# Causal and full attention on one core: score stacks of three bf16 parts against stacks of two 12-bit parts in f32, two heads per stack

### What does this kernel compute?

```python
q = query @ wq + query @ Aq @ Bq * LORA_SCALE      # a1; a2: qkv = x @ w_qkv
k = query @ wk
v = query @ wv + query @ Av @ Bv * LORA_SCALE
q, k = apply_rope(split(q), sin, cos), apply_rope(split(k), sin, cos)      # a1 only
scores = jnp.einsum('bhqd,bhkd->bhqk', q, k) / jnp.sqrt(jnp.float32(dh))
scores = jnp.where(causal[None, None], jnp.float32(-1000000000.0), scores)  # a1 only
attn = jax.nn.softmax(scores, axis=-1)
out = jnp.einsum('bhqk,bhkd->bhqd', attn, v)
```

### What does the change do?

q and k are split into two parts: the high one is the f32 value with its 12 lowest bits cleared by a bitwise and on VectorE, the low one is the rest, by a subtraction on GpSimd. Their four products take 32 partitions, so that with a row for zero or one and two rows for the maximum a stack has 35 rows. Heads 0 and 1 of a group have their stacks from partition 0, heads 2 and 3 from partition 64. Stacks are held as float32r, and the score matmuls read them so. Consecutive score matmuls mostly take turns between the halves. The mask is no longer a matmul: in mx VectorE adds it while it takes the maximum of a diagonal unit (tensor_tensor_reduce), and in a_probs GpSimd sets the masked part of a diagonal block to zero (affine_select), for which the values matmul waits. The rows of ones are set by memset, and the DMA fills of the unused rows go. The maxima are split in two parts before they are turned.

```diff
-PARTS = 3
+PARTS = 2
 STACK = PARTS * PARTS * DH
-FIXED = 64
-MROW = 96
+HALF = 64
+ZROW = STACK
+MROW = ZROW + 1
+SROWS = MROW + PARTS
+HI_BITS = -4096
...
     units = []
     for qc in range(NCH):
-        for j in range(HG):
+        for pr in range(2):
             for qb in range(QPC * qc, QPC * qc + QPC):
                 for ck in range(NCH):
                     w = min(CH, (qb + 1) * P - ck * CH) if causal else CH
                     if w > 0:
-                        units.append((j, qb, ck, w))
+                        units += [(2 * e + pr, qb, ck, w) for e in range(2)]
...
-        m["qs"] = sb("qs", [P, SLOTS, NCH, HG, CH], BF16)
-        m["ks"] = sb("ks", [P, SLOTS, HG, T], BF16)
+        m["qs"] = sb("qs", [P, SLOTS, NCH, HG // 2, CH], F32R)
+        m["ks"] = sb("ks", [P, SLOTS, HG // 2, T], F32R)
         m["vst"] = sb("vst", [P, SLOTS, KB, HG, VW])
-        m["parts_q"] = nc.dram_tensor("parts_q", (PARTS, DH, NCH, B * H, CH), BF16, kind="Internal").ap()
-        m["parts_k"] = nc.dram_tensor("parts_k", (PARTS, DH, B * H, T), BF16, kind="Internal").ap()
+        m["parts_q"] = nc.dram_tensor("parts_q", (PARTS, DH, NCH, B * H, CH), F32, kind="Internal").ap()
+        m["parts_k"] = nc.dram_tensor("parts_k", (PARTS, DH, B * H, T), F32, kind="Internal").ap()
...
-        for n in ("ident", "identb", "mask_kq", "mask_qk"):
+        for n in ("ident", "later"):
             nc.gpsimd.memset(m[n][:], 0.0).then_inc(cleared, 1)
-        pool.wait_ge(cleared, 4)
-        for n in ("ident", "identb"):
-            nc.gpsimd.affine_select(out=m[n][:], in_=m[n][:], compare_op=ALU.not_equal, fill=1.0, base=0,
-                                    pattern=[[-1, P]], channel_multiplier=1).then_inc(squares_set, 1)
-        nc.gpsimd.affine_select(out=m["mask_kq"][:], in_=m["mask_kq"][:], compare_op=ALU.is_ge, fill=MASKED,
-                                base=0, pattern=[[1, P]], channel_multiplier=-1).then_inc(squares_set, 1)
-        nc.gpsimd.affine_select(out=m["mask_qk"][:], in_=m["mask_qk"][:], compare_op=ALU.is_ge, fill=MASKED,
-                                base=0, pattern=[[-1, P]], channel_multiplier=1).then_inc(squares_set, 1)
+        pool.wait_ge(cleared, 2)
+        nc.gpsimd.affine_select(out=m["ident"][:], in_=m["ident"][:], compare_op=ALU.not_equal, fill=1.0, base=0,
+                                pattern=[[-1, P]], channel_multiplier=1).then_inc(squares_set, 1)
+        nc.gpsimd.affine_select(out=m["later"][:, CH - P:CH], in_=m["later"][:, CH - P:CH], compare_op=ALU.is_ge,
+                                fill=MASKED, base=0, pattern=[[-1, P]], channel_multiplier=1).then_inc(squares_set, 1)
...
         nc.gpsimd.memset(m["vst"][:], 0.0).then_inc(cleared, 1)
-        pool.wait_ge(cleared, 5)
-        nc.gpsimd.memset(m["vst"][:, :, :, :, DH:DH + 1], 1.0)
+        pool.wait_ge(cleared, 3)
+        nc.gpsimd.memset(m["vst"][:, :, :, :, DH:DH + 1], 1.0).then_inc(cleared, 1)
+        for e in range(2):
+            pool.wait_ge(cleared, 4 + e)
+            nc.gpsimd.memset(m["qs"][HALF * e + ZROW:HALF * e + ZROW + 1].bitcast(F32), 0.0).then_inc(cleared, 1)
...
-        def fill(to, value):
-            rows = to.shape[0]
-            sp.dma_start(to,
-                         value[0:rows, :].unsqueeze(1).to_broadcast([rows, SLOTS * HG * NCH, CH])
-                         ).then_inc(m["stacks_filled"], 16)
...
-        sp.wait_ge(rope_loaded, 32)
-        sp.wait_ge(fixed_set, 2)
-        fill(m["qs"][FIXED:].rearrange("p s n j c -> p (s n j) c"), nothing)
-        k_rows = m["ks"][:].rearrange("p s j (n c) -> p (s j n) c", c=CH)
-        fill(k_rows[FIXED:MROW], nothing)
-        fill(k_rows[MROW:MROW + PARTS], all_ones)
-        fill(k_rows[MROW + PARTS:], nothing)
...
-        nc.vector.memset(nothing[:], 0.0).then_inc(fixed_set, 1)
-        nc.vector.memset(all_ones[:], 1.0).then_inc(fixed_set, 1)
+        for e in range(2):
+            nc.vector.memset(m["ks"][HALF * e + ZROW:HALF * e + SROWS].bitcast(F32), 1.0).then_inc(m["stacks_filled"], 1)
...
-            def take_rest(n):
-                dve.wait_ge(part1, n + 1)
-                if n >= 2:
-                    dve.wait_ge(part3, n - 1)
-                nc.vector.tensor_tensor(rest[:, n % 2, :], source[n % 2], parts[:, columns(n)[0], 0, columns(n)[1]],
-                                        ALU.subtract).then_inc(rest1, 1)
+            def take_high(n):
+                dve.wait_ge(whole, n + 1)
+                nc.vector.tensor_scalar(parts[:, columns(n)[0], 0, columns(n)[1]].bitcast(I32), source[n % 2].bitcast(I32),
+                                        HI_BITS, None, ALU.bitwise_and).then_inc(part1, 1)
...
-            def second(n):
-                act.wait_ge(rest1, n + 1)
-                which, cols = columns(n)
-                nc.scalar.activation(parts[:, which, 1, cols], rest[:, n % 2, :], ACT.Copy).then_inc(part2, 1)
-            for what, n in plan:
-                if what == "rest":
-                    second(n)
-                    continue
-                act.wait_ge(whole if rope else made, n + 1)
-                which, cols = columns(n)
-                nc.scalar.activation(parts[:, which, 0, cols], source[n % 2], ACT.Copy).then_inc(part1, 1)
+            for n in ns:
+                if not rope:
+                    act.wait_ge(made, n + 1)
+                    if n >= 2:
+                        act.wait_ge(part2, n - 1)
+                    nc.scalar.activation(source[n % 2], bank[n % 2], ACT.Copy).then_inc(whole, 1)
                 if n % 2 == 1:
                     g = n // 2
...
-                pool.wait_ge(part2, n + 1)
+                pool.wait_ge(part1, n + 1)
                 which, cols = columns(n)
-                nc.gpsimd.tensor_tensor(parts[:, which, 2, cols], rest[:, n % 2, :], parts[:, which, 1, cols],
-                                        ALU.subtract).then_inc(part3, 1)
+                nc.gpsimd.tensor_tensor(parts[:, which, 1, cols], source[n % 2], parts[:, which, 0, cols],
+                                        ALU.subtract).then_inc(part2, 1)
...
-    negmax = sb("negmax", [P, SLOTS, NCH, HG * QPC])
-    mrows = sb("mrows", [HG * QPC, SLOTS, NCH, P])
-    mrest = sb("mrest", [HG * QPC, 2, P])
-    zeros = sb("zeros", [HG * QPC, P])
-    mparts = sb("mparts", [HG * QPC, SLOTS, NCH, PARTS, P], BF16)
+    negmax = sb("negmax", [P, SLOTS, NCH, 2, HG * QPC // 2])
+    negparts = sb("negparts", [P, SLOTS, NCH, 2, PARTS, HG * QPC // 2])
+    MP = PARTS * HG * QPC
+    mparts = sb("mparts", [MP, SLOTS, NCH, P])
+    masked_unit = sb("masked_unit", [P, RING, CH]) if causal else None
+    diagonals = [h for h, (qc, kb, _, _) in enumerate(steps) if causal and kb * P >= qc * CH]
+    ND = len(diagonals)
...
             def load(it, slot, start):
-                for p in range(PARTS):
-                    rows = slice(PARTS * DH * p, PARTS * DH * (p + 1))
-                    q_part = m["parts_q"][p, :, :, bass.ds(start, HG), :].rearrange("d c j t -> d c (j t)")
-                    sp.dma_start(qs[rows, slot, :, :, :], q_part.unsqueeze(0).to_broadcast([PARTS, DH, NCH, HG * CH])
+                for e in range(2):
+                    heads = bass.ds(start + 2 * e, 2)
+                    for p in range(PARTS):
+                        rows = slice(HALF * e + PARTS * DH * p, HALF * e + PARTS * DH * (p + 1))
+                        q_part = m["parts_q"][p, :, :, heads, :].rearrange("d c j t -> d c (j t)")
+                        sp.dma_start(qs[rows, slot, :, :, :].bitcast(F32),
+                                     q_part.unsqueeze(0).to_broadcast([PARTS, DH, NCH, 2 * CH])
+                                     ).then_inc(stacks_in[slot], 16)
+                    k_parts = m["parts_k"][:, :, heads, :].rearrange("p d j t -> (p d) (j t)")
+                    sp.dma_start(ks[HALF * e:HALF * e + STACK, slot, :, :].bitcast(F32),
+                                 k_parts.unsqueeze(0).to_broadcast([PARTS, PARTS * DH, 2 * T])
                                  ).then_inc(stacks_in[slot], 16)
-                    k_parts = m["parts_k"][:, :, bass.ds(start, HG), :].rearrange("p d j t -> p d (j t)")
-                    sp.dma_start(ks[rows, slot, :, :], k_parts).then_inc(stacks_in[slot], 16)
             def send_max(it, slot, c):
                 sp.wait_ge(mparts_ready, NCH * it + (c + 1))
-                for p in range(PARTS):
-                    sp.dma_start(qs[MROW + p:MROW + p + 1, slot, c, :, :].rearrange("o j (k q) -> o (j k) q", q=P),
-                                 mparts[:, slot, c, p, :]).then_inc(mrows_in[c], 16)
+                for e in range(2):
+                    sp.dma_start(qs[HALF * e + MROW:HALF * e + SROWS, slot, c, :, :].bitcast(F32),
+                                 mparts[MP // 2 * e:MP // 2 * (e + 1), slot, c, :]).then_inc(mrows_in[c], 16)
             BATCH_STORED = 16 * 2 * PARTS
             projected["store"](sp, 0)
...
-            def split(it, slot, c):
```

(137 more changed lines are left out.)

18 lines of the change are left out of this document (2 added, 16 removed).

### What does the profiler show before the change?

How to read it: one execution, slowest core, us unless ns; L and a number is a source line. 1 busy time by engine, 2 the same in 40 slices (tenths; PEclk the granted TensorE clock), 3 DMA queues, 4 the chain that set the end, 5 groups by cost and what they waited for, 6 DMA issues and landing times. The chain is left out here.

```text
span 934.4 us, 16036 instructions
## 1 busy us (share of the span) xinstructions
PE 793.1 (85%) x4958; PEld 331.7 (35%) x4959; DVE 644.0 (69%) x1365; ACT 471.4 (50%) x588; POOL 179.7 (19%) x336
## 2 busy tenths in 40 slices
PE   5504999998999997559999999899999999970695
PEld 3201344443444434321233333233333332160685
DVE  2904888876878833739888888788888886052364
ACT  1400166564565574320566666566666667920342
POOL 2300102110110201420101010010001011045387
PEclk9955599999999999765899999999999999975798
DMA  7244022102101000250020101010201000462221
GB/s 170 50 110 144 4 52 53 32 22 55 33 21 53 3 1 10 68 144 25 2 52 3 52 1 52 3 52 2 52 2 52 1 1 2 131 180 73 77 88 30
DMA packets 32563, 45.80 MB, mean 49 GB/s; under 512 B 6811, under 2 KB 25388, under 8 KB 31332
## 3 DMA queue, kind: packets, MB, share of 16 engines
q1 hardware_dynamic: 30276, 40.35, 15.9%
q0 software_dynamic: 1600, 3.36, 1.1%
q10 hardware_dynamic: 608, 1.07, 0.5%
HBM read 28.74 MB, written 12.93 MB: 45 GB/s over the span
## 5 line engine op out<-in xcount | busy, mean ns | idle before, releaser
L894 DVE TENSOR_REDUCE a_maxima<-mx 128x1 f32<-128x512 f32 (+3 forms) x896 | 514.0, 627 | 131.7 <-PE mx L750 76.2
L877 ACT ACTIVATE a_probs<-st 128x1024 f32<-128x1024 f32 x448 | 394.4, 931 | 318.3 <-PE st L760 185.1
L747 PE MATMUL mx<-ks,qs 96*128 96x512 bf16 (+3 forms) x896 | 322.8, 389 | 62.0 <-issue 47.9
L760 PE MATMUL st<-qs,ks 128*128 128x512 bf16 (+3 forms) x896 | 253.9, 360 | 1.7 <-ACT a_probs L877 1.5
L777 PE MATMUL po<-a_probs,vst 128*32 128x512 f32 (+3 forms) x1792 | 219.3, 562 | 0.6 <-ACT a_probs L877 0.6
L747 PEld LDWEIGHTS mx<-ks,qs 96*128 96x128 bf16 x896 | 82.0, 99 | 316.0 <-DVE a_maxima L894 207.3
L706 POOL TENSOR_TENSOR a_mparts<-a_mrows,a_zeros 16x128 bf16<-16x128 f32 x32 | 14.2, 444 | 594.4 <-DVEq L910 594.4
L760 PEld LDWEIGHTS st<-qs,ks 128*128 128x128 bf16 x896 | 84.7, 98 | 85.2 <-ACT a_probs L877 21.5
L777 PEld LDWEIGHTS po<-a_probs,vst 128*32 128x32 f32 x1792 | 35.4, 108 | 82.7 <-issue 71.6
L750 PE MATMUL mx<-mask_qk,identb 128*128 128x128 bf16 x256 | 58.3, 237 | 0.0
L763 PE MATMUL st<-mask_kq,identb 128*128 128x128 bf16 x256 | 50.7, 220 | 0.0
(11 more groups left out here) (158 smaller groups left out, 522.6 us busy)
## 6 DMA issues: line engine op xcount, KB each, us to landing
qs<-parts_q SPq DMA_DIRECT2D x48, 192.0 KB
ks<-parts_k SPq DMA_DIRECT2D x48, 192.0 KB
w<-in_L_ffn_w SPq DMA_DIRECT2D x8, 512.0 KB, 7.8
parts_q<-a_probs SPq DMA_DIRECT2D x12, 256.0 KB, 4.8
parts_k<-a_probs SPq DMA_DIRECT2D x12, 256.0 KB, 5.1
slots<-no_token SPq DMA_DIRECT2D x1, 2955.5 KB, 12.1
moe_taken<-slots SPq DMA_DIRECT2D x23, 128.5 KB, 2.2
qs<-nothing SPq DMA_DIRECT2D x1, 1536.0 KB
```

Of the source, the lines that this page charges most:

```text
L747: mm = nc.tensor.matmul(ring[bank][:, 0:w], qs[0:MROW, slot, qb // QPC, j, qb % QPC * P:qb % QPC * P + P], ks[0:MROW, slot, j, ck * CH:ck ...
L760: mm = nc.tensor.matmul(st[pair][:, jj, 0:w], ks[:, slot, j, kb * P:kb * P + P], qs[:, slot, qc, j, q0:CH], start=True, stop=not diagonal)
L877: nc.scalar.activation(probs[:, (2 * h + pair) % PROBS, :, 0:w], st[pair][:, :, 0:w], ACT.Exp).then_inc(exp_done, 1)
L894: nc.vector.tensor_reduce(maxima[:, slot, qb // QPC, QPC * j + qb % QPC, ck:ck + 1], ring[bank][:, 0:w], X, ALU.max).then_inc(ring_read, 1)
```

### How fast was the old version?

| what | before |
| --- | --- |
| time, median of 3 | 937.25 us |
| profiled execution | 934.4 us span |
| TensorE matmul (PE) busy | 793.1 us, 85% |
| TensorE weight loads (PEld) | 331.7 us, 35% |
| VectorE (DVE) | 644.0 us, 69% |
| ScalarE (ACT) | 471.4 us, 50% |
| GpSimd (POOL) | 179.7 us, 19% |
| first and last start of a maximum (L894) | 82.1 us, 786.9 us |
| first and last start of an exponential (L877) | 111.3 us, 816.4 us |

### Did it help?

New time over old: 1.237, so slower.

The changed kernel takes 1181.7 us (median of 4 runs, 1152.9 to 1207.6) against 937.2 us before: slower by a factor of 1.237 (95% interval 1.230 to 1.245). Its runs differ by up to 5% with the share of time that they spend at the low clock (mean clock 0.61 in the two quicker ones, 0.57 and 0.58 in the others); the factor is that of the two quicker ones. The profiled execution took 1163.7 us.

What follows compares the result with a forecast made beforehand. TensorE was taken as the limit of both attentions, VectorE close behind and the limit after the change. Gains of 32 (a2) + 38 (a1) + 6 (projections) = 76 us took 937 to 861 us, range 830 to 905 us.

Steps and rivals of the forecast that it cites:

- strongest counter-case: Score matmuls: halves do not overlap, f32 weight loads stand exposed; about 1011 us; chance of slower 0.08.
- The overlap of the halves: Neighbouring score matmuls in different array halves overlap in pairs, so a step's eight cost roughly half.
- score matmuls in f32 as long as in bf16: Each score matmul was expected to keep about its bf16 duration.
- the other way that was named: f32 weight loads exposed before all 1792 score matmuls, without overlap: 183 us against 109 us removed; chance of slower 0.08.
- The step of a2: In a2 VectorE becomes the limit; at most 0.35 us a step over about 114 steps, 32 us counted.
- 38 us were counted: In a1 VectorE's wait of about 98 us shrinks: 58 us counted, less 20 us of new costs.
- The 76 us that VectorE waited for the mask matmuls: In a1 the maxima waited 76.2 us for the mask matmuls of mx, which the change removes.
- two costs that were counted against the gain: In a1: masked maxima write a tile (10 us), and values wait for GpSimd's masks in diagonal steps (10 us).
- The 109 us of the two mask groups: TensorE time occupied by the mask matmuls of mx and st, which the change removes.
- The start: Shorter split, missing fills and fewer transfers give an estimated 6 us in the two projections.

### Why was the prediction wrong?

The forecast was 861 us, 76 us faster; the kernel became 245 us slower.

**The step that failed: TensorE's clock was taken as given.** The sum priced every matmul at the 2.4 GHz at which the kernel before ran in its attentions, and its strongest counter-case was a missing overlap, not a lower clock. In the changed kernel TensorE was granted 1.2 GHz for 0.93 of a1 and 0.81 of a2 (0.02 of each before), and a step of a2 took 4.16 us there instead of 2.84 us. The two attentions took 235 us longer; nearly nothing else got slower.

**The main cause is the number of rows that the score matmuls name.** They went from 96 and 128 rows to 33 and 35. With only that number raised to 62 and 64, by rows of zeros, the changed kernel took 956.9 us (one run) with a mean clock of 0.84 instead of 0.61: the same instructions, at least 196 us less. The other way round, bf16 stacks of 33 and 35 rows, all in one half so that nothing overlaps, took 1195.3 us with a clock of 0.65. Against that run the kernel before with its masks moved (936.3 us, clock 0.90) differs mainly in its rows, 96 and 128, and in its split into three parts. The f32 type is not needed (1040 us in bf16 with the same halves, clock 0.65), nor the overlap; the moved masks alone leave the clock at 0.90. It is no sharp rule of rows alone: with 72 and 75 rows, one matmul at a time, the kernel before lost only 16 us in its attentions, and with 62 and 64 rows in two halves the clock was high for 0.95 of a2 but only 0.62 of a1, which stays unexplained.

**Busy time doesn't tell this clock.** From 560 to 660 us the changed kernel had TensorE busy for 100.00 of 100 us at a clock of 0.50; with 62 and 64 rows it was busy for 95.28 us of the same stretch at 0.95. The Trainium skill, "TensorE: Matmul & The Clock Gate", section "What's actually happening", has the gate follow how busy TensorE has been recently. Read as the busy share of a profile, that would have kept the clock high here, and the measurement says otherwise: the number of rows that the matmuls name counts as well. More work alone didn't help: with a full-array matmul added before every second score matmul of the maxima, which also cost overlap, it took 1280 to 1465 us at a mean clock of 0.57 to 0.68.

**The overlap of the halves: right; score matmuls in f32 as long as in bf16: only in part.** At 2.4 GHz the scores for the exponentials took 0.39 to 0.40 us in pairs that start together, against 0.38 us before. The Trainium skill, same page, "Part 3: Packing small matmuls — row/col tiling", tells of such concurrent starts, and the trace agrees. But three of the four matmuls of a step whose result VectorE reads (the units) took 0.49 to 0.50 us, with a weight load of 183 ns that starts with them; in bf16 in the same halves they took 0.39 us, with a load of 92 ns. So the other way that was named, f32 weight loads that stand exposed, came true for these. (Its price of 183 us is 185 us by its own rows, 1792 loads at 103 ns more each.)

**The step of a2: right in direction, mis-sized.** I counted on 2.55 us instead of 2.83 us with VectorE as the limit. At full clock it is 2.70 us: VectorE still waits 0.21 us a step for the unit behind the values matmul. The term that was missing is f32: with bf16 in the same halves the values matmul is as long (1.06 us), VectorE takes ten maxima without a wait, and the step is 2.49 us, with VectorE as the limit as forecast. With the clock mostly high (62 and 64 rows) the exponentials of a2 spanned 358 us instead of 367 us: 9 us, not 32 us.

**a1: no gain at all, where 38 us were counted.** The 76 us that VectorE waited for the mask matmuls were read as the price of those matmuls. With the masks moved and nothing else, 512 matmuls and 20 us of TensorE's busy time fell away (793.1 to 772.6 us), and the kernel took 936.3 us, as before. VectorE's wait for TensorE's units from 111 to 360 us went from 44 us, 38 of them put down to mask matmuls, to 36 us, but its idle time from 82 to 361 us only from 73.6 to 72.5 us. A wait is put down to the last instruction of a group; taking that one away leaves the turn-taking. Of the two costs that were counted against the gain, one was not there: VectorE was busy for 645.1 us instead of 644.0 us with the masked maxima, where 10 us had been estimated (the 256 reads of its accumulator, 83 ns each, mostly overlap them). The other was right: the values matmuls waited 11 us for GpSimd's masks, where 10 us had been estimated. The 109 us of the two mask groups were no measure either: matmuls in a pipeline overlap, and their durations don't add up.

**The start: right, too small.** The forecast had 6 us for both projections. The first maximum came 18 us earlier, at 64 us. SyncE's queue had stood for 34 us at the transfer behind the fills of the unused rows (20.19 to 54.33 us), and the parts of q and k could only be stored after it, from 57 us; without the fills the store begins at 32 us. 8 us were lost again between a1 and a2; this was not pursued.

Even with the clock high throughout the forecast would probably have missed. The run with 62 and 64 rows took 956.9 us, of which 38 us are a1's loss against before (287.5 and 249.2 us), where the clock was low for 0.38 of the time. In the stretches of its a1 at 2.4 GHz, the same exponentials took 142 us against 144 us before the change. So at full clock a1 would take about as long as before, and the kernel 911 to 918 us. This is an estimate and was not run; it lies above the range of 830 to 905 us.

### What carries over to other kernels?

Before a change makes matmuls narrower in rows, ask what holds the clock at 2.4 GHz, and price the step at 1.2 GHz too: a fall costs more here (2.70 to 4.16 us) than the packing brings. Where stacks leave rows unused, naming them as zeros cost no time in the matmuls here (2.71 against 2.70 us a step at full clock), and it can be tried in a line or two; it did not make this change a gain (957 against 937 us). Price the removal of an instruction in a tightly linked loop by what would release the waiter next, not by the wait that its name carries.

### What did the runs show of the hardware?

- Naming 29 more rows of zeros in every score matmul of the changed kernel raised the mean granted clock from 0.61 to 0.84 and took off at least 196 us (one run), with the same instructions.
- f32 (float32r) score matmuls of 33 and 35 rows and 512 columns took 0.39 to 0.40 us at 2.4 GHz where their weight load was hidden (0.38 us in bf16), and 0.49 to 0.50 us where it was not; the load took 183 ns in f32 and 92 ns in bf16.
- Matmuls in the two halves of the rows kept separate orders. With the four score matmuls of half 0 placed ahead of those of half 1 in each step, the halves still ran side by side (four scores starting between 622.73 and 623.16 us, ahead of a unit, at 623.58 us, that precedes two of them in the program), and the step stayed 4.16 us. The Trainium skill, "TensorE: Matmul & The Clock Gate", Part 3, "The mechanism", has matmuls start strictly in program order; here the measurement decides.
- A small transfer of 64 KB stood at the head of SyncE's queue for 34 us behind four fills, and for 58.5 us when the three fills of k's stacks covered 8, 3 and 53 rows instead of 32, 3 and 29. Why is not shown.
